# Ternary FFN weights made during the projection stage, and a reordered FFN loop

## The diff under test

The float FFN weights are now loaded in the projection block, in three parts of 128x2048. ScalarE sums their magnitudes after its second pair of tiles, scales them after the fourth and rounds them to bf16 after the sixth; VectorE inverts the sum and limits the parts between pairs of its own. The results go to a tensor in DRAM, and the FFN block loads them as bf16. In the FFN loop VectorE takes the moments of tile t+2 before it multiplies tile t, GpSimd takes the root before it adds the residual of an earlier tile, and the two operations that limit rounded rows to -128..127 are gone (the values are already scaled so that the largest magnitude is 127).

```diff
--- before.py
+++ after.py
 def queries_keys_values
-        def all_turns(engine, turn):
+        def all_turns(engine, turn, *extras):
             pairs = (PAIRS - 3) // 2
-            with engine.Fori(0, pairs) as i:
+            for k, extra in enumerate(extras):
+                turn(2 * k, 0)
+                turn(2 * k + 1, 1)
+                extra()
+            with engine.Fori(len(extras), pairs) as i:
...
         def _(sp):
+            for k in range(2):
+                sp.dma_start(wf[:, k, :].rearrange("p (c n) -> p c n", c=2),
+                             gate_up[:, :, k * 1024:(k + 1) * 1024]).then_inc(part_in[k], 16)
+            sp.dma_start(wf[:, 2, :].rearrange("p (c n) -> p c n", c=8),
+                         args["ffn_down"].rearrange("(c p) n -> p c n", p=P)).then_inc(part_in[2], 16)
+            for k in range(3):
+                sp.wait_ge(part_rounded, k + 1)
+                sp.dma_start(ternary[:, k, :], wq[:, k, :]).then_inc(ternary_out, 16)
...
         def _(pe):
+            def add_sums():
+                pe.wait_ge(summed, 3)
+                nc.tensor.matmul(ps_total[:, :], ones[:, :], sums[:, :], start=True, stop=True).then_inc(total_done, 1)
-            all_turns(pe, turn)
+            all_turns(pe, turn, add_sums)
...
         def _(act):
+            def sum_parts():
+                for k in range(3):
+                    act.wait_ge(part_in[k], 16)
+                    last = nc.scalar.activation(wq[:, k, :], wf[:, k, :], ACT.Abs, accum_out=sums[:, k:k + 1])
+                last.then_inc(summed, 3)
+            def scale_parts():
+                act.wait_ge(wscale_done, 1)
+                act.wait_ge(consts, 5)
+                for k in range(3):
+                    nc.scalar.activation(wf[:, k, :], wf[:, k, :], ACT.Identity, bias=magic[:, :],
+                                         scale=wscale[:, k:k + 1]).then_inc(part_scaled, 1)
+            def round_parts():
+                for k in range(3):
+                    act.wait_ge(part_clipped, k + 1)
+                    nc.scalar.activation(wq[:, k, :], wf[:, k, :], ACT.Copy, bias=-MAGIC).then_inc(part_rounded, 1)
-            all_turns(act, turn)
+            all_turns(act, turn, sum_parts, scale_parts, round_parts)
...
         def _(dve):
+            def invert_total():
+                go = scale_steps.then_wait
+                dve.wait_ge(total_done, 1)
+                go(nc.vector.tensor_scalar(winv[:, :], ps_total[:, :], 1.0 / (1024 * D), 1e-5, ALU.mult, ALU.max))
+                go(nc.vector.reciprocal(wscale[:, :], winv[:, :]))
+                nc.vector.reciprocal(winv[:, :], wscale[:, :]).then_inc(wscale_done, 1)
+            def clip_parts():
+                for k in range(3):
+                    dve.wait_ge(part_scaled, k + 1)
+                    nc.vector.tensor_scalar(wf[:, k, :], wf[:, k, :], MAGIC - 1, MAGIC + 1, ALU.max, ALU.min)\
+                        .then_inc(part_clipped, 1)
-            all_turns(dve, turn)
+            all_turns(dve, turn, invert_total, clip_parts)
 def bitlinear_ffn
         def _(sp):
-                sp.dma_start(wf[:, :, k * F:(k + 1) * F], gate_up[:, :, k * F:(k + 1) * F]).then_inc(part_in[k], 16)
-            sp.dma_start(wdf[:, :, :], args["ffn_down"].rearrange("(c p) n -> p c n", p=P)).then_inc(part_in[2], 16)
-            sp.dma_start(wo[:, :, :], args["att_wo"].rearrange("(c p) n -> p c n", p=P)).then_inc(w_in, 16)
+            sp.dma_start(wo[:, :, :], args["att_wo"].rearrange("(c p) n -> p c n", p=P)).then_inc(w_in, 16)
+                sp.dma_start(wq[:, k, :, :], ternary[:, k, :].rearrange("p (c n) -> p c n", c=2)).then_inc(up_in, 16)
+            sp.dma_start(wdq[:, :, :], ternary[:, 2, :].rearrange("p (c n) -> p c n", c=FC)).then_inc(down_in, 16)
...
         def _(pool):
             def turn(t, b):
                 if exists(t + 3):
                     take(t + 3, 1 - b)
+                if exists(t + 2):
+                    root(t + 2)
                 if exists(t - 1):
                     finish(t - 1, 1 - b)
-                if exists(t + 2):
-                    root(t + 2)
...
         def _(pe):
-            pe.wait_ge(sums_done, 1)
-            nc.tensor.matmul(ps_total, ones[:, :], sums[:, :], start=True, stop=True).then_inc(total_done, 1)
-            pe.wait_ge(wq_done, 3)
             pe.wait_ge(w_in, 16)
...
             turn_x(0)
+            pe.wait_ge(up_in, 32)
+            pe.wait_ge(down_in, 16)
             up(0, 0)
...
         def _(dve):
-            for k, part in enumerate(parts):
-                dve.wait_ge(part_in[k], 16)
-                last = v.tensor_reduce(sums[:, k:k + 1], part, axis=AX.XY, op=ALU.add, apply_absolute_value=True)
-            last.then_inc(sums_done, 1)
...
-            for k, part in enumerate(parts):
-                go(v.tensor_scalar(part, part, wscale[:, k:k + 1], MAGIC, ALU.mult, ALU.add))
-                v.tensor_scalar(part, part, MAGIC - 1, MAGIC + 1, ALU.max, ALU.min).then_inc(part_rounded, 1)
...
-                go(v.tensor_scalar(xr[:, :], xr[:, :], MAGIC - 128, MAGIC + 127, ALU.max, ALU.min))
...
-                go(v.tensor_scalar(z[b][:, :], z[b][:, :], zmul[:, :], MAGIC, ALU.mult, ALU.add))
-                v.tensor_scalar(z[b][:, :], z[b][:, :], MAGIC - 128, MAGIC + 127, ALU.max, ALU.min)\
-                    .then_inc(zr_done, 1)
+                v.tensor_scalar(z[b][:, :], z[b][:, :], zmul[:, :], MAGIC, ALU.mult, ALU.add).then_inc(zr_done, 1)
             def turn(t, b):
                 if exists(t + 1):
                     round_x(t + 1, 1 - b)
+                if exists(t + 2):
+                    add_projection(t + 2)
                 if exists(t):
                     multiply(t, b)
-                if exists(t + 2):
-                    add_projection(t + 2)
```

More of the change, by code:

```diff
@@ L1375, in _, with queries_keys_values @@
                 add_routed(token_tile)
-def queries_keys_values(nc, H, qkv, class_keys, vcls, args):
+def queries_keys_values(nc, H, qkv, class_keys, vcls, winv, ternary, args):
     G = AH // 2
@@ L1399, in queries_keys_values @@
         kpad = m.sb("kpad", [P, AH // 4, 2, 2, 64])
+        wf = m.sb("wf", [P, 3, 2048])
+        wq = m.sb("wq", [P, 3, 2048], BF16)
+        ones = m.sb("ones", [P, P])
+        magic = m.sb("magic", [P, 1])
+        sums = m.sb("sums", [P, 3])
+        wscale = m.sb("wscale", [P, 3])
         ps_xT = m.ps("ps_xT", [P, 2, 2 * P])
@@ L1403, in queries_keys_values @@
         ps_v = [m.ps(f"ps_v{b}", [P, 2, D]) for b in range(2)]
+        ps_total = m.ps("ps_total", [P, 3])
         ps_kT = ps_qk[1].rearrange("p s j d -> p (s j d)").rearrange("p (g t) -> p g t", g=G)
@@ L1424, in queries_keys_values @@
         vcls_out = m.sem("vcls_out")
+        part_in = [m.sem(f"part_in{k}") for k in range(3)]
+        summed = m.sem("summed")
+        total_done = m.sem("total_done")
+        wscale_done = m.sem("wscale_done")
+        part_scaled = m.sem("part_scaled")
+        part_clipped = m.sem("part_clipped")
+        part_rounded = m.sem("part_rounded")
+        ternary_out = m.sem("ternary_out")
         def by_pair(x):
@@ L1450, in _ @@
             sp.dma_start(sin[:, :, :], args["rope_sin"].rearrange("(s p) j -> p s j", p=P)).then_inc(consts_in, 16)
+            gate_up = args["ffn_gu"].rearrange("(c p) n -> p c n", p=P)
+            for k in range(2):
[6 more added lines that the diff above has]
+                sp.dma_start(ternary[:, k, :], wq[:, k, :]).then_inc(ternary_out, 16)
             sp.wait_ge(v_copied, PAIRS + 2)
@@ L1453, in _ @@
             sp.wait_ge(vcls_out, 16)
+            sp.wait_ge(ternary_out, 48)
         @block.gpsimd
@@ L1460, in _ @@
             nc.gpsimd.memset(ident[:, :], 0.0).then_inc(consts, 1)
-            pool.wait_ge(consts, 3)
+            nc.gpsimd.memset(ones[:, :], 1.0).then_inc(consts, 1)
+            nc.gpsimd.memset(magic[:, :], MAGIC).then_inc(consts, 1)
+            pool.wait_ge(consts, 5)
             nc.gpsimd.affine_select(out=ident[:, :], in_=ident[:, :], compare_op=ALU.not_equal, fill=1.0,
@@ L1609, in turn @@
                     rotate(k, b)
+            def invert_total():
[9 more added lines that the diff above has]
+                        .then_inc(part_clipped, 1)
+            scale_steps = Steps(dve, m.sem("dve_scale"), 2)
             for k in range(2):
@@ L1985, in _, with bitlinear_ffn @@
             finish(NB - 1)
-def bitlinear_ffn(nc, H, att, args, out):
+def bitlinear_ffn(nc, H, att, winv, ternary, args, out):
     F = 1024
@@ L1997, in bitlinear_ffn @@
         ident16 = m.sb("ident16", [P, P], BF16)
-        ones = m.sb("ones", [P, P])
         mhalf = m.sb("mhalf", [P, 1])
@@ L2001, in bitlinear_ffn @@
         wo = m.sb("wo", [P, 2, D])
-        wf = m.sb("wf", [P, 2, 2 * F])
-        wdf = m.sb("wdf", [P, FC, D])
-        wq = m.sb("wq", [P, 2, 2 * F], BF16)
+        wq = m.sb("wq", [P, 2, 2, F], BF16)
         wdq = m.sb("wdq", [P, FC, D], BF16)
```

(52 more changed lines are left out.)

## The computation

```python
h = h + _L1_attn_ref(_layernorm(h), W_Q, W_K, W_V, W_O)
h = h + _L1_ffn_ref(_layernorm(h), w_gate, w_up, w_down)

def _weight_quant(w):
    scale = 1.0 / jnp.clip(jnp.mean(jnp.abs(w)), 1e-05)
    return jnp.clip(jnp.round(w * scale), -1.0, 1.0) / scale
def _act_quant(x):
    scale = 127.0 / jnp.clip(jnp.max(jnp.abs(x), axis=-1, keepdims=True), 1e-05)
    return jnp.clip(jnp.round(x * scale), -128.0, 127.0) / scale
def _bitlinear(x, w):
    return jnp.einsum('bsi,oi->bso', _act_quant(x), _weight_quant(w))
gate = jax.nn.silu(_bitlinear(x, w_gate))
up = _bitlinear(x, w_up)
return _bitlinear(gate * up, w_down)
```

## The kernel as it stood

| what | before |
|---|---|
| median of 3 runs | 2728.01 us (2725.67 to 2730.44) |
| the profiled execution's time | 2725.32 us |
| its span | 2723.4 us |
| TensorE busy | 2267.0 us, 83% |
| VectorE busy | 1854.5 us, 68% |
| ScalarE busy | 967.5 us, 36% |
| GpSimd busy | 889.9 us, 33% |
| first transpose of the projection stage | at 1819.5 us |
| first transfer issue of the FFN block | at 2366.84 us |
| mean granted TensorE clock | 0.922 of full |

### Its profile

The page is one execution under the profiler, slowest core; times in us unless marked ns, Lnnn a source line. Parts: engine busy times, 40 slices in busy tenths (PEclk is TensorE's granted clock), DMA queues, the critical chain, the costliest instruction groups (busy, mean ns, idle before and its releaser), DMA issues. The chain is left out here.

```text
span 2723.4 us, 38435 instructions
## 1 busy us (share of the span) xinstructions
PE 2267.0 (83%) x11782; PEld 1788.6 (66%) x11782; DVE 1854.5 (68%) x3991; ACT 967.5 (36%) x2529; POOL 889.9 (33%) x1455
## 2 busy tenths in 40 slices
PE   7966888886669999999999999869789899656665
PEld 4645776765558888888888888757566666423333
DVE  4856999994535555555555554769589888778887
ACT  1113333333213323332322323211267667444444
POOL 2447888862450000000000000645544444111121
PEclk9988999995789999999999999979799999878887
DMA  2113000001142333233554552310000000100000
GB/s 62 54 37 153 0 0 0 0 0 41 58 157 101 136 116 132 100 128 117 190 183 160 188 184 106 90 51 0 3 7 4 6 6 4 55 8 13 13 13 14
DMA packets 60007, 183.40 MB, mean 67 GB/s; under 512 B 8782, under 2 KB 47247, under 8 KB 53408
## 3 DMA queue, kind: packets, MB, share of 16 engines
q1 hardware_dynamic: 42784, 155.18, 15.9%
q0 software_dynamic: 6272, 16.85, 2.0%
q10 hardware_dynamic: 10880, 10.49, 1.1%
HBM read 148.85 MB, written 33.64 MB: 67 GB/s over the span
## 5 line engine op out<-in xcount | busy, mean ns | idle before, releaser
L1235 PE MATMUL ex_ps_up<-ex_xT,ex_wt 128*128 128x256 f32 x2560 | 573.1, 380 | 11.4 <-DMA ex_b<-experts_b_dram 11.3
L1235 PEld LDWEIGHTS ex_ps_up<-ex_xT,ex_wt 128*128 128x128 f32 x2560 | 482.3, 190 | 82.5 <-issue 18.0
L1207 POOL DMA_INDIRECT ex_routed<-ys_dram,place x66 | 65.5, 993 | 936.3 <-DMA ys_dram<-ex_yrow 916.5
L1323 DVE SCALAR_TENSOR_TENSOR ex_gl<-ex_ps_up,ex_wt,ex_x 128x256 f32<-128x256 f32 x320 | 140.1, 479 | 262.1 <-ACT ex_x L1276 262.1
L1235 PE MATMUL ex_ps_up<-ex_xT,shared_w 128*128 128x256 f32 x1088 | 246.2, 384 | 4.1 <-DVE ex_glc L1327 3.5
L1276 ACT ACTIVATE ex_x<-ex_ps_up,ex_wt 128x256 f32<-128x256 f32 x320 | 134.1, 470 | 274.1 <-PE ex_ps_up L1235 274.1
L1235 PEld LDWEIGHTS ex_ps_up<-ex_xT,shared_w 128*128 128x128 f32 x1088 | 208.2, 193 | 33.4 <-issue 4.6
L1281 ACT ACTIVATE ex_th<-ex_glc 128x256 f32<-128x256 f32 x228 | 95.0, 416 | 360.8 <-DVE ex_glc L1327 360.8
L527 POOL TENSOR_TENSOR rec_nrm<-rec_ss,rec_half 128x65 f32<-128x65 f32 x16 | 176.8, 11048 | 15.3 <-DVE rec_ss L717 15.3
L587 PE MATMUL rec_ps_sk<-rec_T,rec_ident 128*128 128x264 f32 (+1 forms) x480 | 130.0, 432 | 51.3 <-DVE rec_T L733 51.1
L1330 DVE SCALAR_TENSOR_TENSOR ex_gate<-ex_th,ex_glc 128x256 f32<-128x256 f32 x228 | 97.1, 426 | 110.0 <-ACT ex_th L1281 110.0
(11 more groups left out here) (283 smaller groups left out, 4684.8 us busy)
## 6 DMA issues: line engine op xcount, KB each, us to landing
ex_wt<-experts_dram SPq DMA_DIRECT2D x40, 2568.0 KB, 9.4
xs_dram<-rec_zero_rows SPq DMA_DIRECT2D x10, 1024.0 KB, 12.2
ex_xrow<-xs_dram SPq DMA_DIRECT2D x40, 256.0 KB, 3.0
ys_dram<-ex_yrow ACTq DMA_DIRECT2D x40, 256.0 KB, 3.1
ex_b<-experts_b_dram SPq DMA_DIRECT2D x41, 128.0 KB, 3.1
tok_xa<-tok_x_dram SPq DMA_DIRECT2D x16, 260.0 KB
tok_xr<-tok_xr_dram SPq DMA_DIRECT2D x16, 256.0 KB, 2.8
out_dram<-ff_res SPq DMA_DIRECT2D x32, 128.0 KB, 1.7
```

The lines of the kernel that those rows point to most:

```text
L1235: last = nc.tensor.matmul(ps_up[h % 2][:, w, k, :], w13[t.w][:, c, w, k, h * P:(h + 1) * P], xT[t.b][:, c, :], start=c == 0, stop=c == 1)
L1323: last = nc.vector.scalar_tensor_tensor(gl[:, k, :], ps_up[h % 2][:, 0, k, :], b13[t.w][:, h, 0, k:k + 1], x3[:, k, :], ALU.add, ALU.mult)
```

## Expected

VectorE was taken to set the FFN loop's pace until the ring of TensorE and ScalarE takes over. Gains of 21.5 and 44 us less 11 us lost made 54.5 us, 2728 to about 2674 us, range 2653 to 2699.

## Timing with the edit

New time over old: 0.9728, so faster.

The kernel after takes 2653.7 us (median of 4 runs, 2652.26 to 2656.2) against 2727.57 us before (4 runs): a ratio of 0.9728, 95% interval 0.9715 to 0.9741, so 73.9 us less.

What follows compares the result with a forecast made beforehand.

Steps and rivals of the forecast that it cites:

- The start of the FFN block: FFN block: TensorE's first product no longer waits 25.0 us for weight making, only 3 to 4 us; about 21.5 us gained.
- The projection stage: Projection block: the weight work moved there exceeds ScalarE's idle gaps and makes VectorE wait; 11 us lost.
- two waits of about 5 us: Projection block: VectorE waits for ScalarE's groups mid-order, for the total and then the scaled parts, about 5 us each.
- The loop: FFN loop: VectorE loses two limiting operations and the wait for the root; 44 us gained.
- the ring of TensorE and ScalarE: FFN loop: gate, rounding, transpose, copy, down, up take over the pace; their only wait for VectorE is 35.3 us.
- somewhat more: FFN loop: gain beyond the 35.3 us wait, as the projection of tile t+2 stops waiting for late moments; 44 us taken.
- the prediction's exception: FFN loop: if TensorE runs at the faster clock more often, VectorE's bound holds and the kernel is nearer 2656 us.
- The two parts of VectorE's gain: FFN loop: limiting operations, some 40 us busy, and the root wait, 28 us, overlap neighbours; about 62 us from VectorE alone.
- The rival, that VectorE would be tied to the projection behind the up product: FFN loop keeps its pace while weight work stalls projections by 35 us; 2741 us, chance of slower 0.03.

## Looking back

### Why the prediction was right in direction and 20 us short

The main cause of the 73.9 us is that VectorE sets the pace of the FFN loop and had two operations and a wait taken off its path. The loop's change alone, with the weights left where they were, gained 64.6 us (2659.45 against 2724.03 us). In the loop VectorE was busy 244.6 us and idle 53.1 before, and busy 213.4 and idle 23.6 after; its waiting for GpSimd's root fell from 32.7 to 1.9 us in the whole block. The 2653.7 us measured lie only 0.7 us inside the forecast range of 2653 to 2699.

- **The start of the FFN block, 21.5 us predicted: right.** The first product of the block started 22.2 us sooner relative to the attention's end, since only the output matrix is waited for (4.56 us).
- **The projection stage, 11 us predicted to be lost: slightly low, and put together otherwise.** It grew by 13.5 us, from 114.3 to 127.8. Of two waits of about 5 us that VectorE was to have, the one for the total came (3.74 us) and the one for the scaled parts nearly didn't (0.27 us). In its place stood two things without a price of their own: limiting the three parts took VectorE 5.65 us, waits included, and the pipeline started again from empty after the stop for the total, once more 5.41 us of waiting for the projections, whose first 8 matmuls ran at the slower clock (3.62 against 1.89 us). With the weights moved and nothing else, the kernel gained 8.9 us net.
- **The loop, 44 us predicted: this is the step that failed.** The prediction said that VectorE alone could give 62 us, but that the ring of TensorE and ScalarE (gate, rounding, transpose, copy, down, up) would take over first, since TensorE's only wait for VectorE was 35.3 us, before the transpose of the rounded tile. It was not the only one: before the output projection TensorE waited another 23.4 us for VectorE's moments, which the prediction counted in as "somewhat more". The two waits, 58.7 us, came down to 6.0, and the loop and its tail became 66.7 us shorter. A tile takes 7.4 us after, 9.3 before (237.0 and 297.7 us over 32 steps).
- **The clock rose too, as the prediction's exception had it.** Over the loop TensorE's mean granted clock was 0.82 of full before and 0.89 after, and the 8 matmuls of the up product took 1.89 us in 18 of 31 tiles of the loop, against 11 of 31 before, where the others took 2.5 to 3.6. The prediction named this as the way to 2656 us, priced it as the exception, and it is what came. The clock can't be the cause of the whole gain: with the new order alone the loop became 32.4 us shorter at a mean clock of 0.82, as before. How much of the rest needed the rise stays open. With the new order alone TensorE waited 13.2 us and ScalarE 6.0 us for VectorE; by an estimate from these, 265.3 less 19.2 us over 32 steps, the ring at that clock would take some 7.7 us a tile, too near to 7.4 to say whether it would have held the loop up.
- **The two parts of VectorE's gain, taken as 62 us together: slightly low.** Leaving out the limits alone gained 41.1 us, the new order alone 31.4 us. The limit of z is not a 0.69 us operation: it took about 1.10 us where GpSimd's residual addition was already running, and its mean, 0.93 us, belongs in the sum without a discount. Together they gained 64.6 and not 72.5 us, for GpSimd's work now runs beside other VectorE operations: the normalisation takes 0.54 instead of 0.44 us and the scaling of z 0.83 instead of 0.75, 5.7 us in all (15.2 + 27.3 against 12.2 + 24.6).
- **The ring is not far away.** With six of eight chunks of the down product left out, the loop took 229.1 us, 7.9 less, at a mean clock of 0.82. VectorE's idle time stayed the same (23.7 against 23.6 us) and its busy time fell from 213.4 to 205.4 us, as GpSimd's work came to lie before its operations and not beside them.
- **The rival, that VectorE would be tied to the projection behind the up product: did not happen.** VectorE waits 0.7 us for it over the 28 tiles of the loop.
- **The order on GpSimd matters by itself.** With the moments early but the root put back behind the residual, the kernel took 2670.07 us, 16 us more, with 22.9 us of waiting for the root.

The Trainium skill, page "SBUF — State Buffer", section "SBUF: two separate sides", says that VectorE and GpSimd share a port pair, which certain VectorE operations or a GpSimd instruction, whichever starts first, hold for the whole instruction, the other blocked meanwhile. The trace of before agrees: over all 33 tiles the limit of z was longer (1.09 to 1.17 us instead of 0.69) just where the residual had started first, and where the limit had started first it kept its time and a residual that began 0.36 us behind it took 0.93 us instead of 0.73.

### What to carry to other kernels

Before a gain is capped by another engine, add up all of that engine's waits for the pacing one, over every group of its rows: here 23.4 us stood beside the 35.3 that were counted. Such a cap also comes from rows in which the engine was being kept waiting, here at a lower clock than it had afterwards. Price a removed operation by its mean over all executions, since what a neighbour adds to it is removed too, and expect some of that to come back on the next operation. When a value crosses to another engine and back, check the order on both sides: here the root had to be ahead of the residual as well as the moments ahead of the multiplication.

### What was not expected of the hardware

A 128x1024 float32 operation on VectorE, with the same shapes and operands each time, took 0.693 us at its shortest and 1.095 us in the median over 33 tiles. What decided was which engine had started first. In the 19 tiles in which GpSimd's 128x256 residual addition was already running, the operation took 1.09 to 1.17 us; in 12 tiles in which the addition began 0.23 to 0.63 us after it, it kept its 0.69 or 0.70 us and the addition took up to 1.05 us instead of 0.72. The same 128x256 normalisation ranged from 0.400 to 0.823 us in the kernel after. Shortening TensorE's work by six matmuls a tile took 5.9 us off two VectorE operations without removing any of VectorE's waits, only by moving GpSimd's operations in time.
